# Graph network with residual and LayerNorm: n and z kept in PSUM, and the degree products moved behind the reset product

**Profiler page.** One profiled execution on the slowest core, in us unless ns is written; L12 is line 12 of the kernel. 1 busy time (PEld: TensorE's weight loads), 2 busy tenths in 40 slices (PEclk: granted clock), 3 DMA queues, 4 the chain that ended last, 5 costly groups with the idle time before them and its releaser, 6 DMA issues.

```text
span 1109.7 us, 15479 instructions
## 1 busy us (share of the span) xinstructions
PE 1037.3 (93%) x3895; PEld 503.4 (45%) x3895; DVE 866.7 (78%) x2172; ACT 763.0 (69%) x1904; POOL 790.9 (71%) x791
## 2 busy tenths in 40 slices
PE   4899999999999999999959899999999999999990
PEld 2444454445454454544424444444544454454440
DVE  4889988888878888788847887777877877878862
ACT  1396887999988999889957765555556555554331
POOL 6777777777777777775027377777777777777775
PEclk9899999999999999999979999999999999999995
DMA  6799899999999999999867544344334434333310
GB/s 208 240 313 362 286 311 340 314 375 347 318 341 320 362 348 337 323 331 349 294 225 226 168 125 114 115 128 120 116 119 122 116 118 126 117 112 100 104 53 30
DMA packets 125229, 246.04 MB, mean 222 GB/s; under 512 B 25742, under 2 KB 62521, under 8 KB 125140
## 3 DMA queue, kind: packets, MB, share of 16 engines
q1 hardware_dynamic: 96820, 193.47, 50.7%
q0 software_dynamic: 25088, 49.87, 15.3%
q10 hardware_dynamic: 3232, 1.72, 0.6%
HBM read 143.64 MB, written 102.88 MB: 222 GB/s over the span
## 4 chain that ended last, share of the span: by engine, by line
PE 50%; ACT 20%; DVE 18%; issue 7%; DMA 3%; POOL 1%; SPq 1%; ACTq 0%; DVEq 0%; POOLq 0%
ACT lnbuf L771 11%; PE psN L598 5%; DVE st L881 4%; PE psI L599 4%; PE psI L600 4%; PE psR L581 4%; PE psR L583 4%; PE psZ L603 4%; PE psR L585 4%; PE psZ L605 4%; PE psZ L604 4%; PE psV L633 2%; PE psS L558 2%; ACT psV L793 2%; PE psH L619 2%
## 5 line engine op out<-in xcount | busy, mean ns | idle before, releaser
L771 ACT ACTIVATE lnbuf<-lnbuf,small 128x128 f32<-128x128 f32 (+1 forms) x784 | 321.7, 488 | 13.8 <-DVE small L1038 13.7
L445 POOL DMA_INDIRECT srcbuf<-h_rows,pos x196 | 193.1, 985 | 113.2 <-DMA h_rows<-rows 53.7
L477 POOL DMA_INDIRECT out_rows<-h,idx x196 | 201.1, 1026 | 75.6 <-issue 52.5
L445 POOL DMA_INDIRECT dstbuf<-in_x,idx x192 | 194.8, 1015 | 58.5 <-issue 57.0
L445 POOL DMA_INDIRECT srcbuf<-in_x,idx x192 | 192.5, 1003 | 60.0 <-issue 57.0
L757 ACT ACTIVATE rn<-rn,bias 128x512 f32<-128x512 f32 x98 | 70.7, 722 | 127.6 <-DVE rn L1001 127.2
L881 DVE BATCH_NORM_STATS2 st<-lnbuf 128x6 f32<-128x256 f32 x392 | 148.1, 419 | 1.9 <-DMA lnbuf<-in_x 1.8
L745 ACT ACTIVATE rn<-psR,bias 128x512 f32<-128x512 f32 x98 | 66.7, 681 | 93.4 <-PE psR L589 78.1
L977 DVE TENSOR_TENSOR_SCAN aT<-same,aT,psS 128x512 f32<-128x512 bf16 x96 | 122.1, 1272 | 1.8 <-PE psS L558 1.8
L752 ACT ACTIVATE zz<-psZ,bias 128x512 f32<-128x512 f32 x98 | 66.5, 679 | 69.1 <-PE psZ L605 69.1
L1015 DVE TENSOR_TENSOR dd<-zz,dd 128x512 f32<-128x512 f32 x98 | 67.4, 688 | 55.0 <-ACT zz L752 54.9
(11 more groups left out here) (189 smaller groups left out, 1827.2 us busy)
## 6 DMA issues: line engine op xcount, KB each, us to landing
lnbuf<-in_x SPq DMA_DIRECT2D x97, 512.0 KB, 7.4
out_rows<-lnbuf SPq DMA_DIRECT2D x97, 512.0 KB, 6.6
same<-rows_d SPq DMA_DIRECT2D x98, 128.0 KB
deg_rep<-deg_d SPq DMA_DIRECT2D x98, 128.0 KB
h_rows<-srcbuf SPq DMA_DIRECT2D x49, 256.0 KB
xd_spill<-dstbuf SPq DMA_DIRECT2D x49, 256.0 KB, 5.2
h_rows<-rows SPq DMA_DIRECT2D x49, 256.0 KB
dstbuf<-xd_spill SPq DMA_DIRECT2D x49, 256.0 KB, 2.7
```

What stands on the lines that cost most here:

```text
L445: nc.gpsimd.indirect_dma_start(out=buf[:, tcol(t)], out_offset=None, in_=rows_of, in_offset=bass.IndirectOffsetOnAxis(ap=index(t), axis=0) ...
L477: nc.gpsimd.indirect_dma_start(out=out, out_offset=bass.IndirectOffsetOnAxis(ap=idx[:, 2, c:c + 1], axis=0), in_=h1[:, tcol(c)], in_offset ...
L771: last = nc.scalar.activation(lnbuf[s % LN_RING][0:n, r, :], lnbuf[s % LN_RING][0:n, r, :], ACT.Identity, bias=small[v][0:n, 4, c:c + 1], ...
```

**Timings so far.**

- median of 3 runs: 1113.23 us (1111.6 to 1116.47)
- profiled execution, its own time: 1111.45 us
- its span in the profile: 1109.7 us
- PE (TensorE) busy: 1037.3 us, 93%
- DVE (VectorE) busy: 866.7 us, 78%
- ACT (ScalarE) busy: 763.0 us, 69%
- POOL (GpSimd) busy: 790.9 us, 71%
- products of round 1: from 33 to 561 us
- products of round 2: from 586 to 1078 us

**Computes.**

```python
for t in range(2):
    m = concatenate([h[src], h[dst]], -1) @ W_msg[t].T + b_msg[t]
    agg = segment_sum(m, dst)
    gi = agg @ W_ih[t].T + b_ih[t]
    gh = h @ W_hh[t].T + b_hh[t]
    r = sigmoid(ir + hr)
    z = sigmoid(iz + hz)
    n = tanh(inn + r * hn)
    h = where(has_msg, (1 - z) * n + z * h, h)
out = layernorm(x + h)
```

**Modification.** Sigmoid(z) is written back into psZ and the tanh into psI, where VectorE reads them, so the tile zz goes. As psI now holds n until h is updated, and psZ holds z until it is multiplied, the degree products into them wait for `updated` and `zd_done` of the step before (until now `npre_done` and `z_ready`). The hidden product of n (psN, of which the reset takes its operand) is issued ahead of the three degree products instead of behind them. Sigmoid(r), which writes rn, waits for the tanh of the step before in place of the update. In round 1 the count product reads the turned rows in psD and not their copy hT (it still waits for the copy); the next turn into psD waits for that read.

```diff
-        zz = sb("zz", [P, SLOTS])
@@ turn_dst
                 if b >= 1:
                     pe.wait_ge(hT_ready, b)
+                    pe.wait_ge(scanned, b)
@@ gates
                 pe.wait_ge(scanned, g + 1)
                 nc.tensor.matmul(psR[:, :], WD[t][:, r_], dhT[v][:, :], start=False, stop=False)
+                if g >= 1:
+                    pe.wait_ge(rh_done, g)
+                nc.tensor.matmul(psN[:, :], WH[t][:, 2 * P:3 * P], h, start=True, stop=True).then_inc(n_done, 1)
                 pe.wait_ge(degl_in[d], (g // 3 + 1) * 32)
                 if b == 0:
                     pe.wait_ge(w_ready, t + 1)
                 nc.tensor.matmul(psR[:, :], WB[t][:, r_], degl[d][:, :], start=False, stop=True).then_inc(r_done, 1)
                 if g >= 1:
-                    pe.wait_ge(npre_done, g)
+                    pe.wait_ge(updated, g)
                 nc.tensor.matmul(psI[:, :], WB[t][:, n_], degl[d][:, :], start=True, stop=False)
                 if g >= 1:
-                    pe.wait_ge(z_ready, g)
+                    pe.wait_ge(zd_done, g)
                 nc.tensor.matmul(psZ[:, :], WB[t][:, z_], degl[d][:, :], start=True, stop=False)
-                if g >= 1:
-                    pe.wait_ge(rh_done, g)
-                nc.tensor.matmul(psN[:, :], WH[t][:, 2 * P:3 * P], h, start=True, stop=True).then_inc(n_done, 1)
@@ sigmoid_r
                 if g >= 1:
-                    act.wait_ge(updated, g)
+                    act.wait_ge(tanh_done, g)
@@ sigmoid_z
                 act.wait_ge(z_done, g + 1)
-                if g >= 1:
-                    act.wait_ge(zd_done, g)
-                nc.scalar.activation(zz[:, :], psZ[:, :], ACT.Sigmoid, bias=bias[g // NB][:, 1:2])\
+                nc.scalar.activation(psZ[:, :], psZ[:, :], ACT.Sigmoid, bias=bias[g // NB][:, 1:2])\
@@ tanh
-                nc.scalar.activation(rn[:, :], rn[:, :], ACT.Tanh, bias=bias[g // NB][:, 2:3]).then_inc(tanh_done, 1)
+                nc.scalar.activation(psI[:, :], rn[:, :], ACT.Tanh, bias=bias[g // NB][:, 2:3]).then_inc(tanh_done, 1)
@@ times_deg
-                nc.vector.tensor_tensor(dhT[v][:, :], deg_rep[v][:, :], hT[v][:, :] if t == 0 else h1[:, cols(b)],
+                if g >= 2:
+                    dve.wait_ge(z_done, g - 1)
+                nc.vector.tensor_tensor(dhT[v][:, :], deg_rep[v][:, :], psD[:, :] if t == 0 else h1[:, cols(b)],
                                         ALU.mult).then_inc(scanned, 1)
@@ h_minus_n, update
-                nc.vector.tensor_tensor(dd[:, :], hT[g % 2][:, :] if t == 0 else h1[:, cols(b)], rn[:, :],
+                nc.vector.tensor_tensor(dd[:, :], hT[g % 2][:, :] if t == 0 else h1[:, cols(b)], psI[:, :],
                                         ALU.subtract).then_inc(diff_done, 1)
...
-                nc.vector.tensor_tensor(dd[:, :], zz[:, :], dd[:, :], ALU.mult).then_inc(zd_done, 1)
+                nc.vector.tensor_tensor(dd[:, :], psZ[:, :], dd[:, :], ALU.mult).then_inc(zd_done, 1)
...
-                nc.vector.tensor_tensor(h1[:, cols(b)] if t == 0 else hT[g % 2][:, :], rn[:, :], dd[:, :],
+                nc.vector.tensor_tensor(h1[:, cols(b)] if t == 0 else hT[g % 2][:, :], psI[:, :], dd[:, :],
                                         ALU.add).then_inc(updated, 1)
```

**Forecast.** TensorE was taken to set the pace, with ScalarE close behind in round 1. Waits of 5 to 15 us over 49 steps, less a few us for the old wait, gave +4 us: 1117 us, range 1107 to 1130.

**Outcome.** Slower: a run takes 1.1% more time than it did.

The changed kernel takes 1127.88 us (median of 5 runs, 1122.5 to 1128.46) against 1113.23 us (5 runs too, 1111.6 to 1116.47): ratio 1.0114, 95% interval 1.0094 to 1.0133. It is slower by 1.1%.

The account below looks back on a forecast made before the run.

Parts of the forecast that it names:

- The pace and the limit: Whole kernel: TensorE sets the pace; in round 1 ScalarE stands close behind, 98.67 against 92.08 us busy of 100.
- The new wait: Round 1: the product into psI needs the update of h, so TensorE would stand about 0.9 us in the step read.
- shift of phase: Round 1: most of the 0.9 us is not paid in each step, as ScalarE starts its sigmoids after the banks are ready.
- The old wait: Round 1: degree product into psZ idle 32.0 us in 38 steps until sigmoid(z); some 13 us of it real TensorE idle time.
- The step that failed: Cost of waiting for the update: 0.1 to 0.3 us on each of 49 steps, less a few us, so +4 us.
- ScalarE's uneven steps: TensorE has less room for them, hence 0.1 to 0.3 us on each of 49 steps.
- Round 2: Update ends at 805.01 us, psI product would start near 806.3, 1.3 us later: nothing is added.
- The case for a faster kernel: Hidden product fills the wait, updates come in time, 13 us of idle won back: 1100 us; faster by over 0.5%, chance 0.14.

**Why the time came out as it did.**

The kernel went from 1113.23 to 1127.88 us (ratio 1.0114, 1.0094 to 1.0133). The main cause is that TensorE can no longer refill the banks psI and psZ while VectorE is late with the update of h. With n and z put back in SBUF, and everything else of the change kept, the kernel took 1111.02 us, ratio 0.9984 (0.9969 to 0.9998). So the two holds (n kept in psI until the update, z in psZ until its product) together cost 1.3%, and the rest of the change gains 0.2%, with an interval that only just leaves out 1. A long wait is paid twice, as idle time and as half clock behind it, and the second is the larger part: of the 17.0 us between the two profiled spans, TensorE's idle time grew by 6.6 us and the busy time of its 3895 products by 10.4 us.

**The pace and the limit.** The prediction said that TensorE sets the pace and that ScalarE stands close behind it in round 1. That held: from 230 to 330 us TensorE is 98.67 us busy before and 95.49 after, ScalarE 92.08 and 89.59. In round 2 after 700 us TensorE is busy 100.00 us of 100 before and after.

**The new wait.** It said that the product into psI would have to wait for the update in place of sigmoid(z), about 0.9 us in an ordinary step, mostly as a shift of phase. The direction was right and the mechanism the right one: TensorE's idle time ahead of the product that waits rose from 10.7 us in 14 steps (psZ, behind sigmoid(z)) to 23.4 us in 17 steps (psI, behind the update). The old wait that it read as 32.0 us in 38 steps was misread: 21.3 us of that in 24 rows stand ahead of weight loads and 10.7 us in 14 rows ahead of products, often the same wait. It did say that only some of it was real idle time, so the sum did not suffer. Ordinary steps do cost little: in one of them, at 308.6 us, TensorE stood 0.28 us.

**The step that failed: the size, read from an ordinary step.** The forecast was +4 us (0.1 to 0.3 us on each of 49 steps, so 5 to 15 us, less a few us for the old wait); it came out +14.65 us in the medians. It put these small sums on every step, for ScalarE's uneven steps. But it is VectorE's order that is uneven, and the waits are not spread over the steps: five of 2.3 to 4.3 us make up 16.1 of the 23.4 us. The estimate was read from no step in which VectorE runs the root chain of the LayerNorm. There the chain stands ahead of the update in VectorE's program order and takes 2.85 us (279.56 to 282.41 us), and the wait is up to 3.67 us in round 1 and 4.30 us in round 2, not 0.9. The old wait was on ScalarE, which does not go through that chain: in the kernel with n and z in SBUF TensorE refilled both banks 2.3 us before the update was done. A phase shift is free only as long as the next step can take it up; TensorE, itself the pace, has no room to make good a wait of 4 us. The measured time lies inside the stated range of 1107 to 1130 us, 2 us from its upper end. With neither the chain nor the clock in the sum, the width of the range did that and not its working, and the higher chance stood on a change within 0.5% (0.46, against 0.40 for slower by more).

**The term that was left out: the clock.** In the changed kernel, after 3.7 us of idle time, TensorE's granted clock was 0.50 (1.2 GHz) from 284 to 290 us and then 1.00 again. The prediction has no term for it. Over the profiled execution the mean granted clock fell from 0.974 to 0.965. Worked out in slices of 2 us, as TensorE's busy time times what the clock lacks to 1, that is 11.1 us of work before and 21.9 us after: 10.8 us more, close to the 10.4 us by which the busy time grew and over half of the 17.0 us. It goes with the holds: 9.7 us and a mean clock of 0.976 with both put back, 21.3 us and 0.965 with only n back, 20.0 us and 0.966 with only z back. The sum is an estimate: with only n back it grew by 10.2 us and the busy time by 7.8. The dips stand behind waits, but not behind each (none behind 2.40 us at 216 us, one behind 1.05 us at 405 us). No run separated the clock from the waits that bring it down. The Trainium skill ("TensorE: Matmul & The Clock Gate", What's actually happening) says that the throttled clock is the default state and that activity releases it; the trace agrees: the clock is down behind the wait, TensorE then works without a gap at half clock, and full clock is back.

**Round 2.** The prediction added nothing there, from one step in which the update came 1.3 us ahead of the psI product. The late part of round 2 bears this out, but its early steps still carry LayerNorm roots: TensorE stood twice, 0.56 us at 611 us and 4.30 us at 636 us; ahead of the second VectorE went through three chains one behind the other, and behind it TensorE worked at 0.50 of full clock from 636 to 640 us. Round 2 grew by 4.2 us.

**The hidden product ahead of the degree products.** The case for a faster kernel was that it fills the wait and the 13 us of TensorE's idle time are won back. It may fill a little: with that product alone put back behind them, the kernel took 1131.95 us, ratio 1.0157 (1.0116 to 1.0199) against 1.0114 (1.0094 to 1.0133) with it ahead, and TensorE stood 25.6 us in place of 23.4. But 0.86 us is not much against a wait of 4. Its price, a later sigmoid(r), did not show: ScalarE's idle time there rose from 78.1 to 126.4 us in the kernel with n and z in SBUF, which is not slower.

**The two holds.** With only n back in SBUF the kernel took 1120.76 us (1.0051, 1.0025 to 1.0077), with only z back 1123.32 us (1.0074, 1.0054 to 1.0094). Each of the holds brings most of the wait (18.3 us with z held, 24.3 us with n held, 23.4 us with both), because z*(h-n) and the update stand one behind the other after the chain.

**What stays open.** That the root chain itself is the part of VectorE's order that matters is seen in the timelines of the long waits (those that end at 116, 216, 284, 505 and 636 us all end behind a chain and the two operations of the update) but was not isolated by a run. Moving the chain behind the update made the changed kernel take 1151.67 us and the kernel before 1150.4 us, because ScalarE then waited for the coefficients (63.4 us in 25 steps against 13.7 us in 20); on top of that the change cost only 0.1%. Nor was the kernel before run with the two holds alone. Which part of the rest of the change brings the 0.2% was not tried.

**What to carry to other kernels.**

A result kept in its PSUM bank ties the next refill of that bank to the last reader of the result; before doing so, look at what stands ahead of that reader in its engine's program order, in the worst step and not in an ordinary one. Where the matmul engine sets the pace, a long wait (3.7 us here) can be paid twice, as idle time and as work at half clock behind it. Work that does not need that result, put ahead of such a wait, can help by its own length at most. And where a view adds the rows of weight loads and products, count the product's alone for the idle time of the matmul engine.

**What the runs showed of the hardware.**

An operation of ScalarE was done sooner with its result in PSUM, but the engine got through no more of them. Sigmoid(z) over 128x512 took 649 ns from psZ to psZ against 679 ns from psZ to SBUF, and the tanh 690 ns from SBUF to psI against 722 ns within SBUF. VectorE's z*(h-n) took 686 ns with z in PSUM and 688 ns with z in SBUF. The group of the changed kernel for sigmoid(z) and tanh (busy us, mean ns, idle before):

```profile
L755 ACT ACTIVATE psI<-rn,bias 128x512 f32<-128x512 f32 x98 | 67.7, 690 | 88.8 <-DVE rn L1001 88.1
...
L750 ACT ACTIVATE psZ<-psZ,bias 128x512 f32<-128x512 f32 x98 | 63.6, 649 | 74.4 <-PE psZ L605 74.4
```

The Trainium skill ("ScalarE: Activation LUTs", Step-by-step: what each stage is for) calls PSUM the lower-latency destination for ScalarE, with the caveat that it is useful only if TensorE doesn't need most of PSUM. The trace agrees on the latency, 30 and 32 ns an operation. It shows no gain in rate: where the next operation follows at once, it starts 0.57 us after sigmoid(z) in the kernel before (first pair) and in the changed one (second pair), and ScalarE is busy 763.0 us before and 763.4 us after.

```profile
309.28 0.68 ACT L752 ACTIVATE zz<-psZ,bias 128x512 f32<-128x512 f32 x1
...
309.85 0.59 ACT L763 ACTIVATE rows<-psH 128x512 f32<-128x512 f32 x1
```

```profile
304.77 0.65 ACT L750 ACTIVATE psZ<-psZ,bias 128x512 f32<-128x512 f32 x1
...
305.34 0.60 ACT L761 ACTIVATE rows<-psH 128x512 f32<-128x512 f32 x1
```

The caveat fits this kernel: TensorE needs the banks for the next step, and holding them cost 1.3%.
